# Residual and late weights loaded batch by batch during attention; rows of the first groups loaded between projections

## The diff under test

Four things differ, all but the waits and the place of `mu_rest` in SyncE's program.

1. The loads of `wo_t`, `ffn_t`, `mu` and `z_all` leave the start. They are now issued in the attention loop, at the end of steps: `wo_t` in steps 0 and 1, `ffn_t` and `mu` in step 3, and the residual of one batch in steps 2, 6, 10 and so on. TensorE and VectorE wait for each where it is first used.
2. The rows of group 0 are loaded before the stores of batch 2, those of group 1 before the stores of batch 4, and those of group 2 before the stores of batch 6. Before, groups 0 and 1 were loaded ahead of the stores of batch 6, and groups 2 and 3 ahead of the stores of batch 7. Group 3 is now loaded after the stores of batch 7.
3. The wait for the landing of all stores stood before the first maxima were written to `qa`; it now stands before the rows of group 4 are loaded, in step 0.
4. VectorE makes `mu_rest` after attention, where it stood before attention.

```diff
@@ -139,7 +139,7 @@
         ps_k, ps_r = [pair[s][:, 0:512] for s in range(2)], [pair[s][:, 512:1024] for s in range(2)]
 
         S = {n: sem(n) for n in (
-            "w_q_in w_k_in w_v_in w_ordered late_weights_in consts_in rope_in z_in mu_in fills masks rows_set mu_ready "
+            "w_q_in w_k_in w_v_in w_ordered wo_in ffn_in consts_in rope_in z_in mu_in fills masks rows_set mu_ready "
             "q_mul qs_mul k_mul ks_mul q_ps qs_ps k_ps ks_ps v_ps v_ready "
             "pair_full pair_free ns_merged ns_hi ns_ready max_ps max_kept unit_ps unit_kept sum_ps z_ready "
             "p2_ready exp_done v_slot mask_done av_done o_ready den_ready "
@@ -211,16 +211,6 @@
             sp.dma_start(xt[:, 1, :], x_t[:, T:2 * T]).then_inc(xt_ld[1], 16)
             sp.dma_start(ident[:, :], eye).then_inc(S["consts_in"], 16)
 
-            for u in range(2):
-                for h in range(G):
-                    sp.dma_start(wo_t[64 * u + 16 * h:64 * u + 16 * h + 16, :],
-                                 w_out[64 * u:64 * u + 64].rearrange("(r h d) o -> h r d o", r=2, h=G)[h]
-                                 ).then_inc(S["late_weights_in"], 16)
-            sp.dma_start(ffn_t[:, :, :], w_ffn).then_inc(S["late_weights_in"], 16)
-            sp.dma_start(mu[:, 0:1], mu_r.rearrange("(p a) -> p a", a=1)).then_inc(S["mu_in"], 16)
-            sp.dma_start(mu[:, 1:2], mu_k.rearrange("(p a) -> p a", a=1)).then_inc(S["mu_in"], 16)
-            sp.dma_start(z_all[:, :, :], x.rearrange("b (i p) d -> p (b i) d", p=128)).then_inc(S["z_in"], 16)
-
             def load(n):
 
                 bb, cc = n // NG, n % NG
@@ -233,31 +223,40 @@
                         sp.dma_start(ka[to, cc, :].bitcast(f32), rows(k_rows, w)).then_inc(qk_ld[cc], 16)
                         sp.dma_start(qa[to, cc, :].bitcast(f32), rows(q_rows, 0)).then_inc(qk_ld[cc], 16)
 
-            def park(m, i, s):
-                done, far = batch(m, i, s, 0), batch(m, i, s, 2)
-                if done and far:
-                    n, ii, ss = far
-                    sp.wait_ge(S["v_ps"], n - 1)
-                    sp.dma_start(xt[:, ss, :], x_t[:, bass.ds(n * T, T)]).then_inc(xt_ld[ss], 16)
-                if isinstance(m, int) and m >= B - 2:
-                    if m == B - 2:
-                        sp.wait_ge(S["rows_set"], 2)
-                        for u in range(2):
-                            sp.wait_ge(parked[u][0], PARKED[u])
-                    for cc in range(2):
-                        load(2 * (m - B + 2) + cc)
-                if done:
-                    n, ii, ss = done
-                    for u, parts in enumerate((q_rows, k_rows)):
-                        sp.wait_ge(lo_done[u], n + 1)
-                        sp.dma_start(parts[n, 0:2].rearrange("a p t -> p a t"),
-                                     split[:, u, ss].bitcast(f32)).then_inc(parked[u][ss], 16)
-                    sp.dma_start(k_rows[n, 2], split[:, 1, ss, 0].bitcast(f32)).then_inc(parked[1][ss], 16)
-
-            turns(sp, park, 1)
-            for u in range(2):
-                for s in range(2):
-                    sp.wait_ge(parked[u][s], PARKED[u] * (B // 2))
+            def late(s):
+                if s < 2:
+                    for h in range(G):
+                        sp.dma_start(wo_t[64 * s + 16 * h:64 * s + 16 * h + 16, :],
+                                     w_out[64 * s:64 * s + 64].rearrange("(r h d) o -> h r d o", r=2, h=G)[h]
+                                     ).then_inc(S["wo_in"], 16)
+                if s == 3:
+                    sp.dma_start(ffn_t[:, :, :], w_ffn).then_inc(S["ffn_in"], 16)
+                    sp.dma_start(mu[:, 0:1], mu_r.rearrange("(p a) -> p a", a=1)).then_inc(S["mu_in"], 16)
+                    sp.dma_start(mu[:, 1:2], mu_k.rearrange("(p a) -> p a", a=1)).then_inc(S["mu_in"], 16)
+                if s % NG == 2:
+                    sp.dma_start(z_all[:, s - 2:s - 2 + NB, :],
+                                 x[s // NG].rearrange("(i p) d -> p i d", p=128)).then_inc(S["z_in"], 16)
+
+            for n in range(B):
+                s = n % 2
+                if n + 2 < B:
+                    sp.wait_ge(S["v_ps"], n + 1)
+                    sp.dma_start(xt[:, s, :], x_t[:, (n + 2) * T:(n + 3) * T]).then_inc(xt_ld[s], 16)
+                if n == 2:
+                    sp.wait_ge(S["rows_set"], 2)
+                    for u in range(2):
+                        sp.wait_ge(parked[u][0], PARKED[u])
+                if n in (2, 4, 6):
+                    load(n // 2 - 1)
+                for u, parts in enumerate((q_rows, k_rows)):
+                    sp.wait_ge(lo_done[u], n + 1)
+                    sp.dma_start(parts[n, 0:2].rearrange("a p t -> p a t"),
+                                 split[:, u, s].bitcast(f32)).then_inc(parked[u][s], 16)
+                sp.dma_start(k_rows[n, 2], split[:, 1, s, 0].bitcast(f32)).then_inc(parked[1][s], 16)
+            load(3)
 
             for s in range(-1, NN):
                 maxed, far = s + 1, s + 4
@@ -268,8 +267,14 @@
                         sp.dma_start(qa[64 * a + KS:64 * a + KM, cc, :].bitcast(f32).rearrange("k (x q) -> k x q", q=128),
                                      nmax_t[16 * a:16 * a + 16, maxed % 2, :].bitcast(f32)).then_inc(max_ld[cc], 16)
                 if s >= 0 and far < NN:
+                    if s == 0:
+                        for u in range(2):
+                            for half in range(2):
+                                sp.wait_ge(parked[u][half], PARKED[u] * (B // 2))
                     sp.wait_ge(S["p2_ready"], 10 * (far - NG + 1))
                     load(far)
+                if s >= 0:
+                    late(s)
 
             with sp.Fori(0, B // 2) as i:
                 sp.wait_ge(S["out_ready"], i + 1)
@@ -306,7 +311,6 @@
             pe.wait_ge(S["v_ready"], B)
             pe.wait_ge(S["masks"], 2)
             pe.wait_ge(S["consts_in"], 16)
-            pe.wait_ge(S["late_weights_in"], 16 * 9)
 
             def take(*use):
 
@@ -441,6 +445,8 @@
             def batch_projection(bb):
                 bank = take("project", bb)
                 pe.wait_ge(S["ot_ready"], bb + 1)
+                if bb == 0:
+                    pe.wait_ge(S["wo_in"], 16 * 8)
                 for j in range(NB):
                     mm = pe.matmul(bank[:, 128 * j:128 * j + 128], o_t[:, 128 * j:128 * j + 128],
                                    wo_t[:, :], start=True, stop=True)
@@ -474,6 +480,7 @@
                 if isinstance(m, int) and m == -2:
                     pe.wait_ge(S["exp_done"], 10 * NN)
                 if isinstance(m, int) and m == -1:
+                    pe.wait_ge(S["ffn_in"], 16)
                     pe.wait_ge(S["pair_free"], len(FIRST) * NN)
                     pe.wait_ge(S["z_ready"], B)
                 if mid:
@@ -641,10 +648,6 @@
                             dve.tensor_tensor(dst[:, u, :], ps_qk[a], table[:, :], ALU.mult).then_inc(mul_of[a], 1)
 
             turns(dve, rotate, 1)
-            dve.wait_ge(S["mu_in"], 32)
-            dve.tensor_scalar(mu_rest[:, :], mu[:, :], -1.0, 1.0, ALU.mult, ALU.add).then_inc(S["mu_ready"], 1)
-            dve.wait_ge(S["z_in"], 16)
-
             def largest(dst, src):
                 return dve.tensor_reduce(dst, src, AX.X, ALU.max, negate=True)
 
@@ -690,6 +693,7 @@
 
             def batch_sum(bb):
                 dve.wait_ge(S["sum_ps"], bb + 1)
+                dve.wait_ge(S["z_in"], 16 * (bb + 1))
                 z = z_all[:, bb * NB:bb * NB + NB, :]
                 dve.tensor_tensor(z, bank_of("project", bb)[:, :].rearrange("p (i d) -> p i d", i=NB), z,
                                   ALU.add).then_inc(S["z_ready"], 1)
@@ -802,6 +806,8 @@
                 if s == NN + 1:
                     mix(-3, -2, 1)
 
+            dve.wait_ge(S["mu_in"], 32)
+            dve.tensor_scalar(mu_rest[:, :], mu[:, :], -1.0, 1.0, ALU.mult, ALU.add).then_inc(S["mu_ready"], 1)
             dve.wait_ge(S["mu_ready"], 1)
 
             def mix_rest(m, i, s):
```

## The computation

```python
q, k, v = split(x @ W_qkv.T)            # 16 heads of 8 channels
q, k = rope(q), rope(k)
p = softmax(causal(q @ k.T / sqrt(8)))
x = layernorm(x + (p @ v) @ W_out.T)
x_prev = shift(x, 1)                    # the token before, zero at the start
xr, xk = mu_r*x + (1-mu_r)*x_prev, mu_k*x + (1-mu_k)*x_prev
out = sigmoid(xr @ W_r.T) * (square(relu(xk @ W_k.T)) @ W_v.T)
x = layernorm(x + out)
```

## Where the time went without the edit

| | |
|---|---|
| median of 3 runs | 404.25 us |
| profiled execution | 402.81 us, span 401.1 us |
| TensorE matmul busy | 338.3 us (84%) |
| VectorE busy | 309.4 us (77%) |
| ScalarE busy | 235.1 us (59%) |
| GpSimd busy | 164.5 us (41%) |
| chain that ended last | PE 69%, DVE 8%, issue 6%, SPq 5%, DMA 5%, ACT 4% |
| moved through the transfer queue | 35.28 MB |

### One profiled run, no edit

One profiled execution on the slowest core, in us unless ns is written; L12 is line 12 of the kernel. 1 busy time (PEld: TensorE's weight loads), 2 busy tenths in 40 slices (PEclk: granted clock), 3 DMA queues, 4 the chain that ended last, 5 costly groups with the idle time before them and its releaser, 6 DMA issues.

```text
span 401.1 us, 8996 instructions
## 1 busy us (share of the span) xinstructions
PE 338.3 (84%) x3184; PEld 194.2 (48%) x3184; DVE 309.4 (77%) x486; ACT 235.1 (59%) x432; POOL 164.5 (41%) x284
## 2 busy tenths in 40 slices
PE   5569958399999999999999999999999996567810
PEld 2325534155555555655555555655654443345610
DVE  2728869378888888898888898898988534689974
ACT  2303330067777677777777767677767773666633
POOL 9515540033443343344334443443344331276734
PEclk9959985589999999999999999999999997699965
DMA  5788967422232233223222232233222000000007
GB/s 146 194 302 288 321 170 229 145 56 58 70 79 70 58 84 79 56 61 85 71 61 63 72 87 58 55 83 82 58 56 56 4 2 2 1 0 0 2 0 210
DMA packets 22666, 35.83 MB, mean 89 GB/s; under 512 B 5216, under 2 KB 11104, under 8 KB 22624
## 3 DMA queue, kind: packets, MB, share of 16 engines
q1 hardware_dynamic: 22624, 35.28, 31.2%
HBM read 22.15 MB, written 12.58 MB: 87 GB/s over the span
## 4 chain that ended last, share of the span: by engine, by line
PE 69%; DVE 8%; issue 6%; SPq 5%; DMA 5%; ACT 4%; DVEq 1%; POOL 0%; ACTq 0%; POOLq 0%
PE ps_av L421 20%; PE single L383 15%; PE pair L344 12%; PE pair L330 7%; PE pair L293 4%; DMA xt<-in_x_t 3%; PE single L445 2%; SPq L233 2%; PE single L430 2%; SPq L234 2%; PE single L372 2%; PE single L437 1%; DMA k_rows<-split 1%; DVE x L733 1%; PE single L489 1%
## 5 line engine op out<-in xcount | busy, mean ns | idle before, releaser
L546 ACT ACTIVATE probs<-single 128x512 f32<-128x512 f32 x320 | 173.4, 596 | 82.4 <-PE single L383 80.7
L649 DVE TENSOR_REDUCE nmax<-pair 128x8 f32<-128x1024 f32 (+2 forms) x160 | 190.6, 1221 | 35.8 <-PE pair L330 35.1
L886 POOL TENSOR_SCALAR_AFFINE_SELECT probs<-probs 128x512 f32<-128x512 f32 x128 | 79.7, 635 | 155.7 <-ACT probs L546 155.5
L383 PE MATMUL single<-qa,ka 64*128 64x384 f32 (+3 forms) x512 | 86.5, 371 | 7.8 <-DMA qa<-nmax_t 5.9
L421 PE MATMUL ps_av<-probs,vs 128*32 128x512 f32 (+3 forms) x1024 | 88.6, 441 | 0.1
L344 PE MATMUL pair<-ka,qa 62*128 62x512 f32 (+3 forms) x512 | 75.4, 360 | 7.1 <-DMA qa<-q_rows 4.9
L383 PEld LDWEIGHTS single<-qa,ka 64*128 64x128 f32 x512 | 47.3, 187 | 69.0 <-ACT probs L546 54.9
L330 PE MATMUL pair<-future,halves 64*128 64x256 bf16 (+1 forms) x640 | 60.4, 265 | 0.0
L344 PEld LDWEIGHTS pair<-ka,qa 62*128 62x128 f32 x512 | 46.5, 197 | 17.6 <-issue 9.5
L293 PE MATMUL pair<-xt,wqk_t 128*128 128x512 f32 x64 | 34.6, 692 | 12.5 <-DMA xt<-in_x_t 12.5
L856 POOL TENSOR_TENSOR rot<-rot_a,rot_b 128x512 f32<-128x512 f32 x16 | 22.7, 1419 | 23.6 <-DVE rot_b L641 19.3
(11 more groups left out here) (73 smaller groups left out, 304.8 us busy)
## 6 DMA issues: line engine op xcount, KB each, us to landing
ka<-k_rows SPq DMA_DIRECT2D x128, 64.0 KB, 2.6
qa<-q_rows SPq DMA_DIRECT2D x128, 64.0 KB, 2.7
q_rows<-split SPq DMA_DIRECT2D x8, 512.0 KB, 3.4
k_rows<-split SPq DMA_DIRECT2D x8, 512.0 KB, 3.1
xt<-in_x_t SPq DMA_DIRECT2D x8, 256.0 KB, 3.8
k_rows<-split SPq DMA_DIRECT2D x8, 256.0 KB, 3.8
out<-z_all SPq DMA_DIRECT2D x4, 512.0 KB, 4.4
qa<-nmax_t SPq DMA_DIRECT2D x64, 8.0 KB
```

The lines of the kernel that those rows point to most:

```text
L383: return pe.matmul(bank_of("p2", n, t)[:, at:at + T - 128 * j], ka[rows, cc, tok + 128 * j:tok + 128 * j + 128], qa[rows, cc, tok + 128 * ...
L546: act.activation(probs[:, n % 2, t, :], bank_of("p2", n, t)[:, :], ACT.Exp, scale=SCALE).then_inc(S["exp_done"], 1)
L649: return dve.tensor_reduce(dst, src, AX.X, ALU.max, negate=True)
L886: pool.affine_select(out=view, in_=view, compare_op=ALU.is_ge, fill=0.0, base=0, pattern=[[0, view.shape[1]], [1, 128]], channel_multiplie ...
```

## Forecast, written ahead of the run

TensorE was taken to be the limit from the first second pass on, so gains in the first 78.5 us would stay. Terms: -13.8 + 1.5 + 0.8 = -11.5, about 392.5; clock perhaps one more, so 391.7 us, range 387.5 to 397.0.

## Timing with the edit

Run time went down by 3.0%.

The changed kernel took 391.75 us (median of 4 runs, 390.14 to 393.15) beside 403.78 us for the kernel before. The ratio is 0.9697, with a 95% interval of 0.9651 to 0.9744: faster by 3%. The forecast was 391.7 us.

The account below looks back on a forecast made before the run.

Parts of the forecast that it names:

- these two waits: Before the first second pass: batch 2's projection waiting for its input, and the maxima standing behind rows and the last store's landing; both go.
- 404.25 less 11.5: Whole kernel: the summed change, -13.8 + 1.5 + 0.8 = -11.5 us, giving about 392.5 us before the clock term.
- Batch 2's input would land as TensorE finishes batch 1: Projections: with residual and late weights out of the queue, SyncE issues this input after batch 0's v projection; 7.72 us wait goes.
- The last split would end at 50.2 us: End of projections: VectorE's last split would end near 50.2 instead of 57.8 us, before the separate delay term.
- 1.5 us because `split` slots come free later: Projections: three groups' rows, 1.5 MB, between stores on busy queues would delay the slots of `split` by 1.5 us.
- The first, about 7.5 us: Projections: the earlier batch 2 input would move the rest of the projections by about 7.5 us.
- The reductions would start right behind the last split: After projections: with group 0's rows already loaded, VectorE's reductions begin right after the last split, not 2.1 us later.
- They would take 14.0 us for two groups: Before the second pass: VectorE's reductions for two groups, taken as 14.0 us from the kernel before (59.88 to 73.91).
- the second pass would start 0.5 us behind them: Start of second pass: 50.2 + 14.0 + 0.5 = 64.7 us, 13.8 us earlier, before the delay term.
- Moving the landing wait takes 4.4 us off the path: Before the second pass: the maxima stood behind the last store's 4.40 us landing; that wait moves off the path.
- Attention would lose 0.8 us to the added transfers: Attention: 19 extra issues and 256 KB residual loads meet idle SyncE time and DMA share 0.28; with `mu_rest`, 0.8 us.
- TensorE's clock would give back 1: Around 62 to 90 us: less idling of TensorE at half clock may give back one more us, so 391.7.

## Afterwards

### Why the prediction held, and which of its steps did not

The main cause of the 12 us (403.78 to 391.75) is that the serial stretch before TensorE becomes the limit got 14.7 us shorter. The second pass of attention starts at 63.82 us where it started at 78.50. About two thirds of the gain come from taking 2 MB of residual and the late weights out of the queue ahead of batch 2's input: done alone, that gave 395.95 us against 403.92, with the second pass 9.0 us earlier. The rest comes from loading rows between projections, so that the first maxima no longer wait behind rows, stores and a landing; with the late weights left at the start this gave 397.92 us. No run parts the residual's 2 MB from the eleven small transfers of weights and `mu`, so how much each of them had cost is not shown.

The forecast had these two waits and their direction right. Its number, 391.7 us, came out through errors that nearly cancelled, and that part is luck. A slip in its sum is small: 404.25 less 11.5 is 392.75, where it wrote about 392.5.

The steps, one by one:

- **Batch 2's input would land as TensorE finishes batch 1, and the wait of 7.72 us for it would go.** It did: the projection starts at 14.78 us, 8.5 earlier. In the chain of waits of the kernel before, this input took 9.97 us from its issue to its landing:

```profile
13.28 9.97 DMA xt<-in_x_t
```

  In the changed kernel's timeline it is issued at 10.65 us, and it has landed by 14.78:

```profile
10.65 0.33 SPq L247 DMA_DIRECT2D xt<-in_x_t  x1
```

  So 2.6 us of the 8.5 is the earlier issue, with twelve transfers fewer in front of it on SyncE, and the other 5.9 is the faster landing. The forecast left out that TensorE's clock had fallen during the wait. Before, the granted clock was 0.50 from 24 to 28 us, and this projection took 6.77 us; now it takes 3.60.
- **The last split would end at 50.2 us, plus 1.5 us because `split` slots come free later.** It ended at 51.89, so the sum is right, but the mechanism is not, and both of its terms were too small. The first, about 7.5 us, is what VectorE had lost to the late input. In the projections of the kernel before it waited 8.7 us for TensorE in all, most of it here:

```profile
25.41 0.69 DVE L641 TENSOR_TENSOR rot_a<-pair,cos 128x512 f32<-128x512 f32 x1 [6.05 <-PE pair L293]
```

  In both runs with the late loads moved and the old row order it waited for TensorE not once in the projections, and its last split ended at 49.07 and 49.75 us, 8.7 and 8.0 earlier than before.

  The second term is the price of the rows. ScalarE, which would wait for a slot, never waits for a store in the changed kernel: its waits before writing `split` are all for GpSimd (31.1 us, 15 times). What came late was the input of the next projection. These are TensorE's rows of the changed kernel:

```profile
20.54 3.69 PE L298 MATMUL pair<-xt,wqk_t 128*128 128x512 f32 x8 [1.27 <-DMA xt<-in_x_t]
26.97 3.69 PE L298 MATMUL pair<-xt,wqk_t 128*128 128x512 f32 x8 [1.84 <-DMA xt<-in_x_t]
33.62 5.39 PE L298 MATMUL pair<-xt,wqk_t 128*128 128x512 f32 x8 [2.06 <-DMA xt<-in_x_t]
```

  Only the third of these reached VectorE, whose waits for TensorE begin there and come to 3.4 us by 42 us:

```profile
34.77 0.69 DVE L648 TENSOR_TENSOR rot_a<-pair,cos 128x512 f32<-128x512 f32 x1 [1.21 <-PE pair L298]
...
36.36 0.69 DVE L648 TENSOR_TENSOR rot_b<-pair,sin 128x512 f32<-128x512 f32 x1 [0.90 <-PE pair L298]
```

  The rows of SyncE show why that input was late. It is batch 5's, and could go once batch 3's projection was done (25.1 us), but then two of eight row transfers and three stores were still ahead of it, and it took 5.28 us to land:

```profile
25.84 0.42 SPq L224 DMA_DIRECT2D qa<-q_rows  x1
26.30 0.42 SPq L256 DMA_DIRECT2D q_rows<-split  x1
26.77 0.47 SPq L256 DMA_DIRECT2D k_rows<-split  x1
27.28 0.89 SPq L258 DMA_DIRECT2D k_rows<-split  x1
28.21 1.20 SPq L247 DMA_DIRECT2D xt<-in_x_t  x1
```

  Against the 49.07 us with only the row order put back, the price of the rows was 2.8 us and not 1.5. Part of it is the clock, for batch 5's projection took 5.39 us in this execution; in the run with only the landing wait put back it took 3.69 and the last split ended at 51.42. The median landing of an input was 3.8 us in the kernel before and 4.9 in the changed one, and the transfer engines were busy 0.85 and 0.95 of the time from 23 to 50 us. The Trainium skill, "DMA: Bandwidth & Descriptors", section "Issuing engines are not separate DMA queues", says that transfers started by ScalarE, SyncE or GpSimd all run on the same 16 DMA engines and interleave. Here SyncE starts them all, and that an input lands later among rows and stores agrees with it.
- **The reductions would start right behind the last split.** They do, at 51.80 us. But that is no sooner than with the old row order, where they start at 51.44 and 51.07 us behind an earlier split and a wait: what the rows win here they had cost in the projections.
- **They would take 14.0 us for two groups, and the second pass would start 0.5 us behind them, at 66.2 with the delay.** It started at 63.82. The 14.0 us were mis-sized: they hold eleven reductions, and the eleventh is the first one of group 2 (from 64.30 us in the changed kernel). TensorE's order puts only that group's first matmuls ahead of the second pass, not their reduction. That reduction and the gap before it are 1.5 us. The rest is that the second pass waits neither for the tenth reduction to end (it ran from 62.80 to 64.02 us) nor for the 0.5 us behind it: group 0's maxima were on their way at 60.44 us and had landed in time. This step missed by 2.4 us.
- **Moving the landing wait takes 4.4 us off the path.** The wait goes, but not because it was moved. With the wait put back where it was and all else changed, the kernel took 390.62 us: by the time SyncE is done with the last rows (59.25 us in the changed kernel) the last store, issued by 54.22 us, has landed, and the first maxima left at 60.3 us in that run as against 60.4. What took the wait off the path is that the last store no longer goes out behind sixteen row transfers. In the kernel before it went out at 71.14 us, after the first maxima were ready (68.8 us); now it goes out at 52.88, and they are ready at 60.4. Moving it is worth something only with the old row order, 2.8 us by the medians (395.95 to 393.16 us).
- **Attention would lose 0.8 us to the added transfers, and TensorE's clock would give back 1.** In the profile it lost 3.0 us. The last second pass starts 11.6 us earlier (329.85 and 318.21), not 14.7. Some 0.5 us of that is a wait for maxima that had stood behind four `wo_t` transfers of about 0.6 us each:

```profile
84.40 2.59 SPq L232 DMA_DIRECT2D wo_t<-in_w_out  x4
...
87.04 1.33 SPq L267 DMA_DIRECT2D qa<-nmax_t  x2
...
89.69 0.51 PE L387 MATMUL single<-qa,ka 64*128 64x512 f32 x2 [0.48 <-DMA qa<-nmax_t]
```

  The eight loads of the residual show no such wait in the rest of attention, and `mu_rest` takes 0.15 us. (The idle time of SyncE, on which the forecast also leaned here, stands in no column of the windows that it named.) Most of what is left is the clock, which took where it was to give. Two runs part the two terms. With only the landing wait put back, all late loads are still in attention, and TensorE got its full clock back as early as in the kernel before; attention lost 1.0 us (252.4 against 251.4), close to the 0.8. With the late loads back at the start there are none in attention, but half clock lasted to about 85 us; it lost 2.9 us. These are windows of the kernel before, from the start of its second pass:

```profile
78.00:84.00 6.00, 5.24 (x31) 3.51 (x33) 2.00 (x3) 3.16 (x6) 0.64 (x1) 0.50 0.01 2
84.00:90.00 6.00, 5.49 (x59) 3.07 (x55) 5.37 (x6) 4.34 (x8) 2.89 (x7) 0.99 0.34 83
```

  The same of the changed kernel:

```profile
63.00:69.00 6.00, 5.74 (x35) 3.98 (x35) 3.93 (x5) 3.16 (x6) 1.29 (x4) 0.50 0.00 1
69.00:75.00 6.00, 5.63 (x38) 3.46 (x36) 4.51 (x5) 3.26 (x6) 2.52 (x6) 0.50 0.26 64
75.00:80.00 5.00, 5.00 (x61) 2.75 (x57) 2.94 (x4) 2.87 (x6) 0.64 (x1) 0.93 0.14 45
```

  And of the run in which only the landing wait was put back:

```profile
63.00:69.00 6.00, 5.74 (x37) 3.97 (x39) 3.94 (x5) 3.16 (x6) 1.28 (x4) 0.50 0.00 1
69.00:75.00 6.00, 5.48 (x60) 3.01 (x54) 5.37 (x6) 4.33 (x8) 2.76 (x7) 1.00 0.32 83
```

  In the second stretch the changed kernel's profile has 38 matmuls at a clock of 0.50, the other 60 at 1.00, after starts 0.2 us apart. The kernel before was at half clock for about 6 us behind the start of its second pass, the changed one for about 12.

The median hit the forecast because these misses nearly cancel: 2.4 us more than forecast were won at the start of the second pass, and behind it the forecast had a gain of 0.2 us (1.0 from the clock less 0.8), where the medians leave a loss of 2.7 (14.7 less 12.0). The half us that is left over is the kernel before, at 403.78 us beside the changed one and 404.25 in the forecast. In the two profiles the loss is about 5 us, 3.0 in attention and 1.9 in the channel mix, and so they differ by only 9.7. The changed kernel's profile is the slowest of its four runs, and half clock explains why it is slower than that of the run with the landing wait put back (393.15 and 389.23 us): 2.0 us in attention (254.4 us from the first to the last second pass against 252.4 in the run with the landing wait put back) and 1.7 in the channel mix (53.5 us from there to the last value projection, against 51.8). There the same pair of matmuls took this in the changed kernel:

```profile
337.88 2.07 PE L490 MATMUL pair<-mixed,ffn_t 128*128 128x512 f32 x2 [0.59 <-DVE mixed L747]
```

and this in the run with the landing wait put back:

```profile
335.70 1.12 PE L490 MATMUL pair<-mixed,ffn_t 128*128 128x512 f32 x2 [0.59 <-DVE mixed L747]
```

Over the whole execution, the granted clock was 0.928 in this run of the changed kernel and 0.942 in its fastest (390.14 us). Of the six kernels profiled, one execution each, the one before and the one with the landing wait put back stayed at half clock for 5 to 6 us behind the start of the second pass, and the other four for 10 to 13. Two of these four have the old row order, so the new order is not needed for it. Whether a part of the change makes it likelier, or it differs from execution to execution, the runs don't settle.

### What to carry to other kernels

Where one engine issues all transfers in order, look for what stands in its queue ahead of the first input that the limiting engine waits for, and send what is needed late from the stage that has idle queue time; here that alone was worth 8 us of 404. Where a wait has several things in front of it, moving one of them may bring nothing once another is moved: take each part back alone before crediting it. A wait costs only what reaches the engine that sets the pace: TensorE waited 2.7 us for its inputs in the projections with the old row order, and VectorE, at 4.9 us for a batch, lost nothing by it. A transfer put between others is paid for by whatever stands next in the queue, here the next batch's input, so ask of each row of the issuing engine what it holds up.

### What the runs showed of the hardware

TensorE stayed at half clock while it was nearly always busy: in the changed kernel the granted clock was 0.50 from 63 to 75 us with 11.4 of 12 us busy, after 50 to 63 us with gaps (9.6 of 13 us busy, clock 0.70). In the run with the landing wait put back, where TensorE has the same instructions, it rose to 1.00 at about 69 us from the same position. The same program position can thus run at 1.2 GHz in one execution and at 2.4 in another, for 6 us, which cost about 2 us here. The Trainium skill, "TensorE: Matmul & The Clock Gate", Part 1, says that traces of the gate show two ratios only, half and full, and that the number of slow matmuls varies from run to run; the windows agree, with 0.50 and 1.00 and values between only where a stretch holds both.

The transfers of `wo_t` took SyncE 0.6 us each to issue, where a transfer of rows took 0.42, although they carry 8 KB and not 64.
